# Gram products of a recommendation model: four steps of 16 matmuls per unit in place of two of 32

**Profile.** The page is one execution under the profiler, slowest core; times in us unless marked ns, Lnnn a source line. Parts: engine busy times, 40 slices in busy tenths (PEclk is TensorE's granted clock), DMA queues, the critical chain, the costliest instruction groups (busy, mean ns, idle before and its releaser), DMA issues.

```text
span 618.8 us, 18643 instructions
## 1 busy us (share of the span) xinstructions
PE 578.2 (93%) x8168; PEld 538.7 (87%) x8168; DVE 254.6 (41%) x621; ACT 218.4 (35%) x468; POOL 399.3 (65%) x425
## 2 busy tenths in 40 slices
PE   1888759979999999999999999999999999999997
PEld 0566549978899999999899989998999999998996
DVE  5463623645443344323542344334432353334323
ACT  4695623433332224222432143223422252213211
POOL 6777777777777777777777777777777777200000
PEclk9997958999999999999999999999999999999999
DMA  4453682499828992699449962998179935872490
GB/s 127 133 157 94 204 341 53 149 374 381 323 59 309 335 323 67 228 311 350 142 148 332 333 220 72 326 319 316 53 260 330 337 103 191 308 275 119 164 368 15
DMA packets 30724, 139.94 MB, mean 226 GB/s; under 512 B 8851, under 2 KB 9107, under 8 KB 18355
## 3 DMA queue, kind: packets, MB, share of 16 engines
q1 hardware_dynamic: 17332, 111.46, 49.6%
q0 software_dynamic: 13312, 27.29, 15.3%
HBM read 126.12 MB, written 12.59 MB: 224 GB/s over the span
## 4 chain that ended last, share of the span: by engine, by line
PE 78%; POOL 10%; DMA 4%; issue 4%; DVE 2%; ACT 1%; ACTq 0%; POOLq 0%
PE mp L705 23%; PE mp L706 20%; PE mp L707 20%; POOL G L435 9%; PE gp L809 7%; PE tp L793 6%; DMA G<-tables,idx_all 3%; PE tp L821 2%; PE tp L832 1%; DMA raw<-wstream 1%; ACT staged L517 1%; DVE B L604 1%; DVE B L589 1%; DVE Wring L589 0%; POOL E L417 0%
## 5 line engine op out<-in xcount | busy, mean ns | idle before, releaser
L435 POOL DMA_INDIRECT G<-tables,idx_all x416 | 396.6, 953 | 130.1 <-issue 120.1
L517 ACT ACTIVATE staged<-mp,biases 128x256 f32<-128x256 f32 (+1 forms) x200 | 95.2, 476 | 298.9 <-PE mp L707 283.2
L604 DVE CAST B<-staged 128x256 fp32r<-128x256 f32 x80 | 34.0, 425 | 154.9 <-ACT staged L517 154.5
L604 DVE CAST A<-staged 128x256 fp32r<-128x256 f32 x96 | 40.8, 425 | 113.1 <-ACT staged L517 113.0
L565 ACT ACTIVATE E<-tp 128x512 f32<-128x512 f32 (+1 forms) x128 | 66.6, 521 | 56.2 <-PE tp L793 56.1
L705 PE MATMUL mp<-B,W 128*128 128x256 f32 (+2 forms) x272 | 82.2, 302 | 2.8 <-DVE B L589 2.0
L793 PE MATMUL tp<-ident,G 128*128 128x128 f32 x416 | 69.4, 281 | 10.8 <-DMA G<-tables,idx_all 10.1
L706 PE MATMUL mp<-B,W 128*128 128x256 f32 (+2 forms) x272 | 76.9, 283 | 0.0
L707 PE MATMUL mp<-B,W 128*128 128x256 f32 (+2 forms) x272 | 76.8, 282 | 0.0
L705 PE MATMUL mp<-A 128*128 128x256 f32 x256 | 76.0, 297 | 0.0
L705 PE MATMUL mp<-A,Wring 128*128 128x256 f32 x256 | 76.0, 297 | 0.0
(11 more groups left out here) (84 smaller groups left out, 1108.1 us busy)
## 6 DMA issues: line engine op xcount, KB each, us to landing
Wring<-w_split SPq DMA_DIRECT2D x42, 1024.0 KB
A<-w_split SPq DMA_DIRECT2D x42, 1024.0 KB
G<-tables,idx_all POOLq DMA_INDIRECT x416
raw<-wstream SPq DMA_DIRECT2D x12, 512.0 KB, 6.5
w_split<-Wring SPq DMA_DIRECT2D x6, 1024.0 KB
w_split<-A SPq DMA_DIRECT2D x6, 1024.0 KB, 9.2
raw<-wt SPq DMA_DIRECT2D x5, 512.0 KB, 3.8
raw<-xt SPq DMA_DIRECT2D x2, 384.0 KB, 4.3
```

The lines of the kernel that those rows point to most:

```text
L435: pool.indirect_dma_start(loaded(U, j), None, tables, bass.IndirectOffsetOnAxis(idx_all[:, at:at + 1], 0)).then_inc(gathered[U % 2][k], 16)
L517: last = act.activation(staged[:, (ns - 1) % 2, 0:w], mp[:, mp_bank(st), 0:w], ACT.Relu, bias=biases[:, col:col + 1])
L604: dve.tensor_copy(hi[:, 0:w], whole).then_inc(h_hi, 1)
```

**Timings so far.**

- time, median of 3 runs: 622.02 us (621.67 to 623.11)
- the profiled execution: 620.55 us, span 618.8 us
- TensorE matmul busy: 578.2 us (93%), granted clock 0.977
- TensorE weight load busy: 538.7 us (87%)
- GpSimd busy: 399.3 us (65%)
- VectorE busy: 254.6 us (41%)
- ScalarE busy: 218.4 us (35%)
- Gram matmuls (L809): 4096 records, 54.0 us busy
- Gram copies (L649): 64, median 554 ns

**Reference program.**

```python
def _dlrm_forward(numerical_input, categorical_inputs, emb_tables, bot_params, top_params):
    x = numerical_input                                   # (2048, 13)
    for w, b in bot_params:                               # 13 -> 512 -> 256 -> 128
        x = jax.nn.relu(x @ w.T + b)
    bottom = x
    emb = jax.vmap(lambda tbl, idx: tbl[idx])(emb_tables, categorical_inputs.T)   # 26 tables of 12500 x 128
    concat = jnp.concatenate([bottom[:, None, :], jnp.transpose(emb, (1, 0, 2))], axis=1)
    inter = jnp.einsum('bnd,bmd->bnm', concat, concat)    # Gram matrix of 27 items for each sample
    ti, tj = jnp.tril_indices(NUM_TABLES + 1, -1)
    inter_flat = inter[:, ti, tj]
    pad = jnp.zeros((numerical_input.shape[0], 1), dtype=bottom.dtype)
    y = jnp.concatenate([bottom, inter_flat, pad], axis=1)
    for w, b in top_params[:-1]:                          # 480 -> 1024 -> 1024 -> 512 -> 256
        y = jax.nn.relu(y @ w.T + b)
    w, b = top_params[-1]                                 # -> 1
    return y @ w.T + b
```

**Modification.** GROUPS goes from 8 to 4, so that a Gram step takes 16 samples and a unit has four steps. In front_steps a Gram step of the unit before follows each chunk, where one followed every second chunk. In the first segment HEAD_FRONT gets five more entries, so that the Gram steps stand behind the same dense blocks as the chunks that they follow. gp's declared size stays the same, two PSUM banks; each VectorE copy takes 112 elements per partition in place of 224.

```diff
--- before.py
+++ after.py
@@ -68,7 +68,7 @@
 WIDTH = [min(CHUNK, LOADS - CHUNK * k) for k in range(CHUNKS)]
 FULL = RUN * QUADS
 BOTTOM = TABLES
-GROUPS = 8
+GROUPS = 4
 GRAMS = UNIT // (S * GROUPS)
 FWDS = -(-HALF_ITEMS // CHUNK)
 PAIR_TILES = 3
@@ -131,7 +131,7 @@
     units = range(FIRST_UNIT[seg], FIRST_UNIT[seg] + SEG_UNITS[seg])
     steps = [("chunk", units[0], k) for k in range(CHUNKS)]
     for U in units[1:]:
-        steps += [st for k in range(CHUNKS) for st in [("chunk", U, k)] + ([("gram", U - 1, k // 2)] if k % 2 else [])]
+        steps += [st for k in range(CHUNKS) for st in [("chunk", U, k), ("gram", U - 1, k)]]
     return (steps + gram_steps(units[-1]))[AHEAD if seg > 0 else 0:]
 
 
@@ -200,7 +200,7 @@
 
 
 
-HEAD_FRONT = [3, 5, 8, 10, 11, 13, 13, 15, 16, 16, 18, 20, 20, 22, 23, 23, 25, 27, 27]
+HEAD_FRONT = [3, 5, 8, 10, 11, 11, 13, 13, 15, 15, 16, 16, 18, 18, 20, 20, 22, 22, 23, 23, 25, 25, 27, 27]
 HEAD_RAW = [9, 12, 14, 16, 23]
 HEAD_SPLIT = [24, 26]
 
@@ -317,7 +317,7 @@
         idx_all = sb("idx_all", [P, UNITS * LOADS], I32)
 
         tp = ctx.enter_context(nc.psum_tensor("tp", [P, 2, 512], F32))
-        gp = ctx.enter_context(nc.psum_tensor("gp", [P, 2, 2 * GROUPS, ITEM_PITCH], F32))
+        gp = ctx.enter_context(nc.psum_tensor("gp", [P, 2, 4 * GROUPS, ITEM_PITCH], F32))
         mp = ctx.enter_context(nc.psum_tensor("mp", [P, 2, 512], F32))
         staged = ctx.enter_context(nc.psum_tensor("staged", [P, 2, TILE], F32))
```

**Outcome.** New time over old: 1.0222, so slower.

The changed kernel takes 635.82 us (median of 4 runs, 634.7 to 640.35) against 622.57 us of the kernel before in the same runs: a ratio of 1.0222, 95% interval 1.0184 to 1.026. The profiled execution took 635.08 us with a span of 633.3 us, 14.5 us longer than the span before.

A forecast was written before the change was run, and what follows sets the result against it. TensorE was taken to bound the kernel where the change acts: 15 us for 52 more Gram steps, perhaps 2 us in the head, less some 4 us from faster bursts, sum +13 us: 635 us, range 627 to 641.

The forecast's parts named there:

- TensorE sets the end, and the wait for GpSimd's gathers cannot absorb the loss: Where the change acts: TensorE takes 66.32 us a segment, 52 GpSimd gathers about 64.6 us, so TensorE's loss shows.
- A burst costs 0.29 us besides its matmuls: TensorE's entry and exit around each Gram step: 0.09 us ahead, 0.2 behind; 52 more steps add 15 us.
- The way to the other side: Rival on TensorE: the 0.2 us behind a burst halves with it; with faster bursts, about 622 us; same 0.08.
- Shorter bursts give back some 4 us: Gram matmuls on TensorE: shorter bursts may run closer to the fastest rate, 0.76 us busy against a mean 0.84.
- Twice the copies cost nothing: VectorE's copies of the Gram results double in number at half the size, off the path.
- The head (the work ahead of the first segment) and the end of segment 1 add some 3 us: Head: perhaps 2 us, its first Gram step directly behind its bottom block; segment 1's end: about 4 steps at 0.29 us.

**Why the prediction was right.**

The prediction was 635 us, with a range of 627 to 641; measured were 635.82 us against 622.57 us before, 2.2% slower.

The main cause: the Gram matmuls are column-tiled (each takes one quarter of TensorE's columns), and each unbroken run of them between other matmuls, here called a burst, costs TensorE about 0.28 us besides the matmuls. The change makes two bursts out of one, in stretches where TensorE sets the pace. In the six full segments of dense work that the chain shows, 397.4 us long before, the starts in the traces give 48 bursts at a mean of 0.951 us before and 96 at 0.584 us after, 45.65 and 56.10 us in all: 10.45 of the 11.25 us by which these segments grew. When TensorE issued each Gram step in two parts, with the waits, signals and copies of the kernel before, the time was 637.37 us; when all new steps, waits, signals and copies were kept but two steps stood back to back, it was 622.72 us.

- **TensorE sets the end, and the wait for GpSimd's gathers cannot absorb the loss.** Right. A segment took 66.3 us and its gathers some 64.6 us (an estimate). From 165 to 580 us the chain that ended last has TensorE for some 97% and GpSimd not at all, before and after, so what was added to TensorE showed: six segments grew by 11.25 us.
- **A burst costs 0.29 us besides its matmuls.** Right. A burst of 64 records (two for each matmul) at the fastest rate costs 0.88 us and one of 32 costs 0.58 us, so the fixed part is 2 x 0.58 - 0.88 = 0.28 us. Both edges stayed when the burst was halved: ahead of it 0.09 us more than the 0.117 us between dense starts, and some 0.2 us behind its last record. A lone tiled matmul placed in the dense stream cost 0.37 us, and one of the same 28 columns over the whole array 0.23 us, with no gap ahead of it; whole-array transposes cost 0.117 us for one and 0.445 us for four, which leaves next to no price for a break. So it is the move to column tiles and back that costs, not the break in the dense stream. The restart alone does not show it: the second dense start lies 0.22 us behind the first after a burst, but 0.20 us after transposes too. What differs there is the first dense start, 0.12 us behind the last record of a burst and 0.03 us behind a transpose. By the Trainium skill (TensorEngine Tiling (Array Packing), section Tiling Modes) a change of tiling mode drains TensorE. These runs agree with that in that each trip there and back has a price, 0.28 us; what TensorE does in that time they do not show.
- **The way to the other side: the 0.2 us behind a burst is TensorE catching up with its many instructions, and halves with it.** It did not happen: from the last Gram start to the second dense start behind it the traces have 0.345 us with bursts of 64 and 0.342 us with bursts of 32.
- **Shorter bursts give back some 4 us.** Right in kind, a little large. In the six segments the first and last start of a burst lie 0.633 us apart on average before, 0.563 at the fastest; after, 0.268 and 0.262. The slack went from 48 x 0.07 = 3.4 us to 96 x 0.006 = 0.6 us, so 2.8 us came back there.
- **Twice the copies cost nothing.** Right: VectorE's copies of the Gram results went from 64 of 554 ns to 128 of 353 ns (medians), and with all 128 kept but two steps side by side the time was 622.72 us, a ratio of 1.0005.
- **The head (the work ahead of the first segment) and the end of segment 1 add some 3 us.** Not shown. The profiled execution reached the start of the six segments 3.1 us later than before, and TensorE waited 2.7 us for the bottom column (the small network's output in E) that the Gram steps need, a wait of the kind forecast. But the kernel with all the new steps kept and two of them side by side reached the same point 2.6 us later too, in a profiled execution of 625.32 us where its median is 622.72 us. How much of this part belongs to the change stays open, so that the sum met the measured time within 1 us is partly luck.

**What to carry to other kernels.**

Count how often TensorE goes between whole-array and column-tiled matmuls, and not only how many matmuls there are: here each trip there and back costs 0.28 us, about what 30 of the tiled records take. Where TensorE sets the end, keep tiled matmuls in as few runs as the buffers allow, and take finer steps only where something waits for them; steps can be split for the other engines' sake if they stay side by side in TensorE's order, at no cost seen here. Read such a price from the distance between starts around a burst, less the ordinary spacing: busy time showed 5.4 us (54.0 to 59.4) where the kernel lost 13.

**What the runs showed of the hardware.**

Long runs of the tiled matmuls often pause near their end. This Gram step of the kernel before has 0.90 us for 64 records, where the fastest have 0.76 us:

```profile
340.41 0.90 PE L809 MATMUL gp<-E 128*32 128x28 f32 x64
```

In the six segments 15 of its 48 bursts have a gap of more than 0.045 us between two records, the longest 0.2 us, and never ahead of the 45th record. With 21 of 48 the kernel with two half steps side by side has them too, so a step's boundary in the middle does not prevent them; of the 96 bursts of 32 after the change one has such a gap. The cause was not tried. The pauses hide part of the loss: with every burst at the fastest one's length the kernel before would have been about 3 us faster, and the changed kernel under 1 us (an estimate from the starts).

A whole-array float32 matmul of 28 columns costs more than a transpose of 128: added to the dense stream it took 0.23 us for its two records, where a transpose has one record and takes 0.11 us.

Fewer columns of weights are not what opens the gap ahead of a burst. In the kernel before and after, transposes with 64 columns of weights over 123 rows (7 places) start 0.12 us behind the dense matmul ahead, as a dense one would. Transposes over 64 rows (14 places) start 0.21 us behind it, as the column-tiled ones do; what this costs in all stays open.
